# dt in two buffers by parity, routing products in other steps, and expert numbers read in one go

## The diff under test

`dt` becomes two buffers by the parity of the chunk, so that writing it waits for the readers of two chunks ago, not of the last one; the raw dt shares the buffer `scratch` of the convolution. SyncE reads all 16 expert numbers of a chunk before it issues the first weight load, and issues the weights of batches 2 and 3 one after the other, ahead of the loads of `x_res` and the first store. The search for the indices stays in step 1; the one-hot marks move to step 2, the count product on TensorE from the end of step 1 to step 2 behind the read-out, and the reading of the counts behind the clip of step 2. GpSimd's sum for `h_res` moves from step 11 to step 9.

```diff
         z_act = sb("z_act", [P, 2, TOK])
-        dt_raw = sb("dt_raw", [P, TOK])
-        dt = sb("dt", [P, TOK])
+        dt = sb("dt", [P, 2, TOK])
         dtx = sb("dtx", [P, TOK])
         scratch = sb("scratch", [P, TOK])
+        dt_raw = scratch
         dtx_tok = sb("dtx_tok", [P, NT, D])
...
-            def load_weights(m, q):
+            def load_weights(m, q, experts):
...
                 for u in range(PER):
-                    s = m * PER + u
-                    e = sp.value_load(expert[0:1, q % 2, s:s + 1], min_val=0, max_val=E - 1)
                     sp.dma_start(w_batch[:, m % 2, u, :],
-                                 w_ffn[bass.ds(e + 1, 1)].rearrange("o p f -> (o p) f")).then_inc(w_loaded[m % 2], 16)
+                                 w_ffn[bass.ds(experts[m * PER + u] + 1, 1)].rearrange("o p f -> (o p) f"))\
+                      .then_inc(w_loaded[m % 2], 16)
...
                     sp.wait_ge(expert_done, q + 1)
-                    load_weights(0, q)
-                    load_weights(1, q)
+                    experts = [sp.value_load(expert[0:1, q % 2, s:s + 1], min_val=0, max_val=E - 1)
+                               for s in range(BATCHES * PER)]
+                    load_weights(0, q, experts)
+                    load_weights(1, q, experts)
                     sp.wait_ge(scattered, GATHERS * (q + 1))
...
                         load_slots(m, q)
-                    load_weights(2, q)
+                    load_weights(2, q, experts)
+                    load_weights(3, q, experts)
                 if scan:
...
                     store_slots(0, c - 2)
-                    load_weights(3, c - 2)
                     store_slots(1, c - 2)
...
                             dst = cv if tap == 0 else scratch
+                            if tap == 1 and q >= 1:
+                                pool.wait_ge(dt_done, q)
                             if tap >= 2:
...
                             pool.wait_ge(work_full, work_count("dtx1", c))
-                        nc.gpsimd.tensor_tensor(dtx[:, :], dt[:, :], xs[:, :], ALU.mult).then_inc(dtx_done, 1)
+                        nc.gpsimd.tensor_tensor(dtx[:, :], dt[:, q % 2, :], xs[:, :], ALU.mult).then_inc(dtx_done, 1)
                     if k == 7 and prep:
...
                         inverse_root(mv1[:, :, 1], ve1, rstd1, NT + 1, mv1_done, ve1_done, rstd1_done, c + 2, NT + 1)
+                    if k == 9 and prep:
+
+                        q = c + 1
+                        if later or q >= 2:
+                            pool.wait_ge(work_read, work_count("proj", c))
+                        settle()
+                        nc.gpsimd.tensor_tensor(h_res[:, q % 2, :].rearrange("p (j d) -> p j d", j=NT), h[:, 0:NT, :],
+                                                out_b_row[:, :, :].broadcast_to([P, NT, D]), ALU.add).then_inc(h_res_done, 1)
                     if k == 10:
...
                             nc.gpsimd.tensor_tensor(x2[:, :, :], o[:, :, :], x_res[:, :, :], ALU.add).then_inc(x2_step, 1)
-                    if k == 11 and prep:
-
-                        q = c + 1
-                        if later or q >= 2:
-                            pool.wait_ge(work_read, work_count("proj", c))
-                        settle()
-                        nc.gpsimd.tensor_tensor(h_res[:, q % 2, :].rearrange("p (j d) -> p j d", j=NT), h[:, 0:NT, :],
-                                                out_b_row[:, :, :].broadcast_to([P, NT, D]), ALU.add).then_inc(h_res_done, 1)
                     if k == 11 and norm:
...
                     groups = slice(half * HT * BG, (half + 1) * HT * BG)
-                    nc.scalar.activation(decay[:, groups, n, :], dt[:, tokens].rearrange("p (g b) -> p g b", b=BQ), ACT.Exp,
+                    nc.scalar.activation(decay[:, groups, n, :], dt[:, q % 2, tokens].rearrange("p (g b) -> p g b", b=BQ), ACT.Exp,
                                          scale=neg_a[:, n:n + 1]).then_inc(decay_made[half], 1)
...
                     if k == 1 and ffn:
+                        find_index(c - 2)
+                    if k == 2 and ffn:
                         mark_taken(c - 2)
-                    if k == 2 and ffn:
-                        take_counts(c - 2)
                     if k == 3 and ffn:
...
                         dve.wait_ge(dt_log_done, q + 1)
-                        if q >= 1:
-                            dve.wait_ge(decay_made[1], N * q)
-                            dve.wait_ge(dtx_done, q)
-                        nc.vector.tensor_scalar(dt[:, :], dt_raw[:, :], DT_MIN, DT_MAX, ALU.max, ALU.min).then_inc(dt_done, 1)
+                        if q >= 2:
+                            dve.wait_ge(decay_made[1], N * (q - 1))
+                            dve.wait_ge(dtx_done, q - 1)
+                        nc.vector.tensor_scalar(dt[:, q % 2, :], dt_raw[:, :], DT_MIN, DT_MAX, ALU.max, ALU.min).then_inc(dt_done, 1)
                     if k == 6 and post:
...
                                                 edge[:, :, q], ALU.add, ALU.mult).then_inc(work_read, 1)
+                    if k == 2 and ffn:
+                        take_counts(c - 2)
                     if k == 2 and post:
...
-            def mark_taken(q):
+            def find_index(q):
...
                     nc.vector.max_index(top_i[:, j, :], top_v[:, j, :], lg[:, j, :]).then_inc(index_done, 1)
+
+            def mark_taken(q):
+
                 dve.wait_ge(index_done, NT * (q + 1))
...
                         read_out(k - 1, c)
+                    if k == 2 and ffn:
+                        count_places(c)
                     uses(k, "a", c)
...
                     uses(k, "b", c)
-                    if k == 1 and ffn:
-                        count_places(c)
```

## What the kernel has to compute

```python
h = layernorm(x) * (1 + ca) + sa
xc, z = split(h @ in_proj_w.T + in_proj_b)
xs = silu(depthwise_conv(xc) + conv_b)          # K = 4 taps
dt = clip(softplus(xs @ dt_w.T + dt_b), 0.001, 0.2)
A = -exp(clip(A_log, -5, 2))                     # (128, 32)
for t in range(256):
    state = clip(state * exp(dt_t * A) + dt_t * B_t * x_t, -10, 10)
    y_t = einsum('bn,bdn->bd', C_t, state)
out = (y * silu(z)) @ out_w.T + out_b + h
x = x + ga * (ln_g * normalised(out) + ln_beta)
h = layernorm(x) * (1 + cb) + sb
topv, topi = top_k(softmax(h @ Wg), 2)           # shares renormalised
moe = sum over the 2 experts of share * gelu(h @ Wu[e]) @ Wd[e]
x = x + gb * (gelu(h @ W1) @ W2 + moe)
```

## Where the time went without the edit

| | before |
|---|---|
| median of three timed runs | 1526.19 us |
| the profiled execution: time, and its span | 1520.49 us, 1518.0 us |
| PE busy | 1230.3 us (81%) |
| DVE busy | 986.8 us (65%) |
| ACT busy | 830.5 us (55%) |
| POOL busy | 814.3 us (54%) |
| mean granted TensorE clock | 0.896 of full speed |
| granted TensorE clock in one round, at 802 to 820 us / 823 to 829 us | 1.00 / 0.50 |
| PE idle before `up_ps` L1317, released by the DMA of `w_batch` | 30.9 us |
| `xg<-slots_in` on SyncE, median from issue to landing | 3.2 us |
| `w_batch<-in_w_ffn` on SyncE, median from issue to landing | 3.4 us |

### One profiled run, no edit

One profiled execution on the slowest core, in us unless ns is written; L12 is line 12 of the kernel. 1 busy time (PEld: TensorE's weight loads), 2 busy tenths in 40 slices (PEclk: granted clock), 3 DMA queues, 4 the chain that ended last, 5 costly groups with the idle time before them and its releaser, 6 DMA issues.

```text
span 1518.0 us, 36725 instructions
## 1 busy us (share of the span) xinstructions
PE 1230.3 (81%) x13860; PEld 991.0 (65%) x13860; DVE 986.8 (65%) x2503; ACT 830.5 (55%) x1661; POOL 814.3 (54%) x749
## 2 busy tenths in 40 slices
PE   2489798988888998989888989898888889894642
PEld 0366567767676777777676767686776767673542
DVE  3268676777777777767776777777667776762200
ACT  1664545656566565666665665755556655432321
POOL 2533454465746566575646575665756573426242
PEclk9989888989898998989898989989888989997765
DMA  3000003333333323233333333332333333424342
GB/s 105 15 2 9 16 6 95 97 112 99 113 95 114 101 69 108 68 113 102 112 99 112 92 117 101 89 102 61 114 88 117 92 112 85 126 85 132 111 132 70
DMA packets 148128, 136.08 MB, mean 90 GB/s; under 512 B 15088, under 2 KB 110832, under 8 KB 147952
## 3 DMA queue, kind: packets, MB, share of 16 engines
q1 hardware_dynamic: 138464, 116.27, 27.1%
q0 software_dynamic: 8192, 16.79, 3.6%
q10 hardware_dynamic: 1296, 0.68, 0.2%
HBM read 102.23 MB, written 31.46 MB: 88 GB/s over the span
## 4 chain that ended last, share of the span: by engine, by line
PE 49%; ACT 15%; DVE 10%; issue 9%; SPq 7%; DMA 5%; POOL 4%; DVEq 1%; POOLq 0%; ACTq 0%
PE scan_ps L1167 12%; PE work L1274 9%; ACT decay L656 8%; PE scan_ps L1187 7%; PE up_ps L1317 7%; PE y_ps L1206 5%; PE work L1213 4%; DMA w_batch<-in_w_ffn 3%; DVE state L893 3%; SPq L389 3%; SPq L390 2%; PE work L1245 2%; ACT L642 2%; DVE scan_ps L884 2%; PE up_ps L1313 2%
## 5 line engine op out<-in xcount | busy, mean ns | idle before, releaser
L656 ACT ACTIVATE decay<-dt,neg_a 128x256 f32<-128x256 f32 x1024 | 424.0, 498 | 8.1 <-PE scan_ps L1167 7.1
L893 DVE TENSOR_SCALAR state<-scan_ps 128x512 f32<-128x512 f32 x512 | 329.3, 685 | 137.4 <-PE scan_ps L1187 135.6
L1167 PE MATMUL scan_ps<-ident,decay 128*128 128x128 f32 x2048 | 325.6, 301 | 113.7 <-DVE state L893 108.8
L884 DVE TENSOR_TENSOR scan_ps<-scan_ps,state 128x512 f32<-128x512 f32 x512 | 335.0, 694 | 91.8 <-PE scan_ps L1167 89.2
L1167 PEld LDWEIGHTS scan_ps<-ident,decay 128*128 128x128 f32 x2048 | 249.1, 153 | 172.2 <-DVE state L893 157.3
L1187 PE MATMUL scan_ps<-dtx_tok,b_rows 32*128 32x128 f32 x4096 | 230.0, 310 | 7.3 <-DVE scan_ps L884 7.2
L1187 PEld LDWEIGHTS scan_ps<-dtx_tok,b_rows 32*128 32x128 f32 x4096 | 176.8, 198 | 80.3 <-DVE scan_ps L884 57.9
L530 POOL DMA_INDIRECT slots_in<-h,place x128 | 124.8, 975 | 135.9 <-DVE place L1107 84.3
L675 ACT ACTIVATE xg_t<-work 128x512 f32<-128x512 f32 x64 | 38.2, 597 | 289.2 <-PE work L1213 166.0
L1317 PE MATMUL up_ps<-xg_t,w_batch 128*128 128x128 f32 x1024 | 148.3, 306 | 50.0 <-DMA w_batch<-in_w_ffn 30.9
L1317 PEld LDWEIGHTS up_ps<-xg_t,w_batch 128*128 128x128 f32 x1024 | 138.3, 217 | 59.1 <-issue 57.2
(11 more groups left out here) (147 smaller groups left out, 1470.5 us busy)
## 6 DMA issues: line engine op xcount, KB each, us to landing
w_batch<-in_w_ffn SPq DMA_DIRECT2D x256, 256.0 KB, 3.4
xg<-slots_in SPq DMA_DIRECT2D x64, 256.0 KB, 3.2
slots_out<-yo SPq DMA_DIRECT2D x64, 256.0 KB, 2.9
x_in<-in_x SPq DMA_DIRECT2D x64, 64.0 KB, 2.7
x_res<-in_x SPq DMA_DIRECT2D x64, 64.0 KB, 3.0
out_y<-base SPq DMA_DIRECT2D x64, 64.0 KB, 1.8
slots_in<-xg SPq DMA_DIRECT2D x4, 512.0 KB, 5.6
slots_in<-h,place POOLq DMA_INDIRECT x128
```

The source lines that it names most:

```text
L656: nc.scalar.activation(decay[:, groups, n, :], dt[:, tokens].rearrange("p (g b) -> p g b", b=BQ), ACT.Exp, scale=neg_a[:, n:n + 1]).then_i ...
L884: nc.vector.tensor_tensor(half_of(i), half_of(i), rows_of_state(k + 1, i), ALU.mult).then_inc(decayed, 1)
L893: nc.vector.tensor_scalar(rows_of_state(k, i), half_of(i), -CLIP, CLIP, ALU.max, ALU.min).then_inc(state_done, 1)
L1167: last = nc.tensor.matmul(scan_ps[:, g // 2, g % 2 * D:(g % 2 + 1) * D], decay[:, at // BQ, :, :].rearrange("p n b -> p (n b)"), ident[:, ...
```

## On the chip

New time over old: 0.9564, so faster.

The kernel with the change took 1462.6 us (median of four runs), the kernel before 1526.07 us (median of four). The ratio is 0.9564, with a 95% interval of 0.951 to 0.9619: 4.4% less time, twice what was forecast, though inside the range. One of the four runs fell in a slow state (2047.78 us) and counts in the median but not in the ratio; the other three took 1453.27 to 1466.17 us, and the profile is of the slowest of these.

What follows compares the result with a forecast made beforehand. TensorE, the fuller engine, was taken to bound rounds of about 82 us through its stops. Saving 2.6 us a round, about 40 us in 15 rounds, less some 8 us in emptying, gave 1495 us, range 1450 to 1535 us.

Steps and rivals of the forecast that it cites:

- the sum: All gains and losses added: 2.6 us less a round, about 40 us in 15 rounds, some 8 us back in emptying.
- the dt term: Step 6: the second buffer removes VectorE's 4.3 us wait and TensorE's 4.50 us idle, bringing TensorE to xg 6 us earlier.
- The size of the stop: Step 7, turn of xg: TensorE idles some 6 us, slots issued 4.6 us later and landing in 3.2 us.
- The term of the moves: Moving the one-hot marks and h_res takes away perhaps 1.6 us of stops a round.
- The weights' term: The wait for the weights of batch 3 goes, 30.9 us in all; with low clock about 3.5 us a round.
- The loss at the end: Emptying rounds, where nothing hides SyncE's reads of expert numbers, give some 8 us back.
- The strongest way to the other side: xg lands later, low clock lasts longer, weights gain only their wait: two us more a round, 1555 us; slower 0.26.

Runs made afterwards that it cites:

- SyncE's part alone: The kernel before with only all 16 expert numbers read first and the weights of batch 3 issued right behind batch 2: 1527.66 us, ratio 1.0027.

## Review

### Why the prediction was too small: the sizes of the terms, and what sets a round

The forecast was 31 us less, from 2.6 us gained in each of 15 rounds and 8 us lost at the end; the measured gain is 63.5 us between the medians and 54 us between the two profiled executions. The step that failed is the sum. It counted the three filling rounds like the steady ones, 7.8 us where they gave 17.9; it put the moves of the routing products and of the `h_res` sum at 1.6 us a round where they gave 3.5; and it charged 8 us to the end where 1.9 were lost. Those 54 us divide as follows: 17.9 us in the filling rounds (227.9 to 210.0), 38.1 us in the 12 steady rounds (83.42 to 80.25 us each), and 1.9 us lost at the end (289.0 to 290.9). The last 9 us lie between the profiled executions and the medians: the one before ran 5.6 us faster than its median (1520.49 against 1526.07 us), the one after 3.6 us slower (1466.17 against 1462.6 us). No trace shows what differed.

**What caused the gain.** In the steady rounds it is the moves of the routing products and of the `h_res` sum, with the weights issued earlier; the second dt buffer, which alone gave 2.1 us a round (83.4 to 81.3), adds next to nothing to them. With everything but the second buffer the steady round took 80.6 us and the kernel 1483.6 us (ratio 0.9719); with the buffer as well 80.3 us and 1462.6 us (0.9564). The buffer's own gain in the whole change lies in the filling rounds, 225.4 to 210.0 us, where no expert slots are awaited. Alone it took the kernel to 1479.0 us (0.969), so the parts do not add up: 3.1% less for the buffer alone, 2.8% for all but the buffer, 4.4% together. With the routing products alone put back in their old steps the kernel took 1497.7 us, a steady round 83.2 us: these few small VectorE operations, 1.9 us of cast and marks ahead of a clip that TensorE waits for, are the largest single part of the steady gain.

**The mechanism of the dt term was right.** The prediction said that the buffer would take away 4.5 us of idle TensorE in step 6 and that TensorE would then stand still in step 7, because SyncE's sixteen reads put the slot loads back. That is what the new trace shows in one round: 0.19 us idle in step 6 and 9.52 us in step 7. The turn of `xg` comes 20.8 us behind the expert numbers without the second buffer and 20.6 us with it. TensorE comes to the turn some 6.6 us sooner with the second buffer and waits there; what is freed ahead of that point cannot shorten a round that is tied together there.

**The size of the stop was wrong, and harmed less than it should.** The prediction had about 6 us, with the slots landing 3.2 us after issue; the stop is 9.2 us. The issue was put back 3.6 us on average (10.3 to 13.9 us behind the numbers; 4.7 us in the round shown), where the forecast had 4.6. What it had wrong is the landing. Its 3.2 us were a median over all four slot loads of a round; the first one, for which TensorE waits, took 4.0 us already before and took 6.6 us after. In the round shown the DMA engines were 0.99 busy at 310 GB/s during the stop, and the eight weight blocks ahead of the slots were issued 0.6 us apart instead of 1.04; that this caused the longer landing is argued from the trace, not isolated by a run. The Trainium skill says in "DMA: Bandwidth & Descriptors", section "Issuing engines are not separate DMA queues", that transfers started by ScalarE, SyncE or GpSimd run on the same 16 DMA engines and interleave. The trace agrees: from 784 to 790 us SyncE's loads took 87.1% of the time of the 16 engines and GpSimd's gathers 9.3%. The turn now comes 20.6 us behind the numbers where it came 18.0 us behind them before: 2.6 us lost a round, near the 2.5 us that the prediction put down for it, which is luck, for it had charged them to the low clock behind the stop. That part is smaller: in the 4.9 us behind the turn the granted clock was 0.57 on average against 0.75 before, an estimated 4.9 x 0.18 = 0.9 us a round. In the round shown the granted clock was already 0.60 on average during the stop, and the products were back at full speed 4.8 us after it; over the steady rounds the mean clock is 0.93 against 0.92 before. Much of the low clock fell into time in which TensorE did nothing.

**What the reads cost was shown, not only argued.** With the reads of batches 2 and 3 moved behind the slot loads the stop fell to 4.9 us and the turn to 16.3 us behind the numbers; the kernel took 1398.7 us, a ratio of 0.9161, with a steady round of 75.9 us and an end of 274.4 us. So reading all numbers in one go took 64 us (4.0% of the time before) from what the other parts could give. The slots land 6.7 us behind the issue of the last weight load in both kernels, so the reads hold back the weights and the slots alike. SyncE's part alone, with one dt buffer and the old routing steps, changed nothing that can be told (ratio 1.0027): it took away 2.1 us a round of waiting for the weights and brought in 2.5 us of waiting for the slots.

**The term of the moves was mis-sized.** The prediction gave 1.6 us a round to both moves. Put on top of SyncE's part they gained 3.5 us a round, alone 1.7 us. The prediction had it as the idle time of TensorE alone; the profile of the kernel with the routing products put back shows what was missing, the low clock behind the idle time (1.97 us for transposes that take 1.25), and the comparison of the two runs shows that the moves gain half as much where TensorE still stops for the weights (25.9 us in 12 rounds). The routing products alone, taken back out of the whole change, cost 2.9 us a round; the `h_res` sum was not tried by itself.

**The weights' term was over-sized.** It was put at 3.5 us a round, low clock included. From the turn of `xg` to the next numbers SyncE's part alone gained 2.0 us (65.3 to 63.3), about its 2.1 us of wait and no more. The low clock behind the new stop works against it in the same stretch, so the term by itself was not isolated.

**The filling rounds were forgotten.** The sum treated all rounds as steady, at 2.6 us each. In the filling rounds there is no `xg` to wait for, so the freed dt wait comes through, with its low clock: TensorE's idle time before the transposes of the decays fell from 16.5 to 7.2 us with the buffer alone, and the granted clock rose from 0.925 to 0.960. That is 15.1 us by the buffer alone, 17.9 us in the whole change, where the sum had 2.6 x 3 = 7.8 us. This alone is 10 of the 23 us by which the sum falls short of the profiled difference; the steady rounds give 7 more (38.1 against 31.2), and the end, with 1.9 us lost instead of 8, the last 6.

**The loss at the end was over-sized.** The reads did cost there: TensorE's stops for the slots behind the last steady round grew from 36.1 to 61.1 us, and with half of the reads moved behind the slots the end fell to 274.4 us. But its other idle time fell from 39.0 to 25.4 us. With SyncE's part alone the stops for the slots grew to 54.5 us and the end stayed as long as before (289.0 and 289.1 us). The prediction counted the one side only.

The strongest way to the other side, slots later than reckoned and 1555 us, half happened: the slots landed 3 us later than reckoned. It did not turn the result, because much of the low clock fell into the stop itself and the moves gave more. Those 1555 us lay outside the range that the prediction gave, up to 1535 us, although it gave slower a chance of 0.26.

### What to carry to other kernels

Cut a round of a pipeline at the two ends of its longest hand-over (here the expert numbers, and the first use of what is loaded by them) and ask of each part of a change in which of the two stretches it acts: time freed inside a stretch that a transfer holds at a fixed length is not gained, and time freed in the other is. Reading values into registers ahead of time moves its cost to the front of a queue, so put behind the urgent transfers every read that they don't need. Take the landing time from the load that is awaited, not from a median over all loads of its kind. And count the filling rounds apart, since another wait bounds them.

### What the runs showed of the hardware

A read of one number out of SBUF by SyncE holds its queue for 0.57 us in a row of sixteen; the instruction that reads, TENSOR_LOAD, is 0.27 us of that (median of 256), and an operation on the register another 0.15 us. The Trainium skill gives about 600 ns as the floor of `tensor_load` in "DMA: Bandwidth & Descriptors", section "Latency and other measured facts"; the trace agrees if the whole read is meant, 0.57 us, and not for the instruction by itself.

The first slot load of a round, 256 KB behind eight weight loads of 256 KB, landed 4.0 us after its issue in the median of 13 rounds where those were issued in 8.35 us (the round shown before), and 6.6 us where they were issued in 5.1 us. The DMA engines moved 310 GB/s in all during the stop.

A stop of 9.5 us cost TensorE only some 5 us of lowered clock after it: the granted clock had gone to 0.50, the 1.2 GHz level, during the stop (0.50 from 787 to 791.6 us), and the products were back at the full 2.4 GHz pace by 796.5, 4.8 us after work resumed. Behind the stop of 4.50 us before, it was longer: the transposes at 823.87 us took 1.97 us, and those at 830.42 us, 6.6 us after work resumed, still 1.57 us.
